# Second context attention: scores issued ahead of the turned tiles; end of the self-attention: VectorE's work in another order

## The chip, the cores and the metric

The kernel runs on one core of a Trainium2 chip. A core has five engines that run side by side, each through its own list of instructions in order: TensorE (PE) multiplies matrices into PSUM, VectorE (DVE) and ScalarE (ACT) read and write PSUM and the on-chip memory SBUF, GpSimd (POOL) works in SBUF, and SyncE (SP) starts the transfers from main memory. They meet only in semaphores. The metric is the device time of one execution in microseconds (us), the median of three runs.

## The reference, cut to what matters

A two-level transformer stack over 8 batches of 64 tokens with 256 channels (512 tokens), and a context of 256 tokens per batch:

```
x = x + xattn0(norm(x), context)     # with its own small FFN
x = x + retention(norm(x))
x = x + ffn0(norm(x))                # 8 experts, 7 of them one perturbed copy
x = x + xattn1(norm(x), ctx, ctx)    # the second context attention: 16 heads of 16
x = x + self_attn(norm(x))           # 16 heads of 64, bias by distance, causal
x = x + moe(norm(x))                 # 8 experts, top 2 of 12
```

The two parts that the change touches compute this:

```
# xattn1, per batch b:  q (64 x 256), k and v (256 x 256), 16 heads of 16
s = q @ k.T / 4;  s = where(mask == 0, -1e9, s);  p = softmax(s);  h = p @ v
x += h @ Wo + bo
# self_attn, per batch: 16 heads of 64 over 64 tokens
s = q @ k.T / 8 + bias;  causal mask;  p = softmax(s);  x += (p @ v) @ Wo
# moe: y_e = silu(x @ w1[e].T) @ w2[e].T for all 8 experts, mixed by the router's weights
```

## The kernel before

Every engine has one function, and the order of its work is written out by hand in it. All products of TensorE go through 8 PSUM banks. `job_order()` lists the jobs in TensorE's order; job number i uses bank i mod 8. Before TensorE writes a job it *claims* its bank: it waits until the reader of the job eight places earlier has released it (`claim`, `taken`). Readers wait for `finished(job)`. So moving a job in the list also changes which reader TensorE waits for.

**Second context attention.** One batch is one step i of a loop over 8 batches (plus two steps that drain it). Two batches of 16 heads' scores lie in four tiles s = 0..3 of 128 x 512. Per batch and tile: scores on TensorE (`scores_pair`, L698, two tiles at a time), `masked` on VectorE (L1700 adds the mask and takes the row maximum, L1705 negates it, result in `PR`), the exponential on ScalarE (L1128, also sums), `invert` on VectorE (L1714, reciprocal of the sums), scaling on GpSimd (L2165; ScalarE does one quarter of it, L1160), four transposes on TensorE (`turned_pair`, L624, job dPT), `transposed` on VectorE (L1721, a copy of the turned tile out of PSUM), the product with the values (`pv`, L712, job dO) and `attended` on VectorE (L1640, L1643). The projections of keys (`keys`, L543, job dK) and values (`values`, L590, job dV) of the context stand in the same loop. In step i TensorE works in two halves, tiles 0 and 1 and then tiles 2 and 3: in each it turns the tiles of batch i-1 and computes the scores of batch i; the first half ends with the keys of batch i+1 and the product of batch i-2, the second with the values of batch i. `PR` has one slot per tile s and not one per batch, so `masked(i, s)` waits until TensorE has turned tile s of batch i-1. VectorE's step has the same two halves: mask two tiles, invert the first, copy two turned tiles of batch i-1, invert the second; in the first half then `attended(i-2)`. In steps 1 and 2 VectorE also rounds weights of the self-attention (L1753), and GpSimd subtracts the rounded part in quarters (L2184) in steps 2 to 7.

Below, S01(i) is the scores of tiles 0 and 1 of batch i, S23(i) of tiles 2 and 3, T01(i) and T23(i) the transposes, K(i), V(i) and O(i) the keys, the values and the product.

**End of the self-attention.** Matrices are multiplied here as split pairs: a rounded high part and the rest as a low part (`split_matmul`, L562, three passes). There are four token tiles t = 0..3. For each: `normalised(t)` on VectorE (L1994 to L1996), transposes on TensorE (`turned`, L962), `transposed(t)` on VectorE (L2003), the product with the values (`outputs`, L976), its high part on ScalarE (`outputs`, L1343), its low part on VectorE (`low_outputs(t)`, L2012), and the output projection (`out_project(t)`, 24 instructions of L562). `add_outputs(h)` (L2017) adds the projection of two tiles to x, `norm_half` normalises it for the MoE. `round_weights(e)` and `low_weights(e)` (L1461, L1466) make the high and the low part of expert e's weights, 128 x 2048 each. TensorE's order at the end is out_project(0), turned(2), out_project(1), outputs(2), turned(3), out_project(2), outputs(3), a transpose of the normalised x (L534), out_project(3), the router's logits (L553) and the experts' first layers.

Of the kernel before, what the change touches and what calls it, by code (L numbers as in the profile page):

```python
# [48 lines left out]
ACT = mybir.ActivationFunctionType  # L49
# [35 lines left out]
def job_order():  # L85
# [115 lines left out]
    out.extend([("c2", 1, 0), ("c2", 1, 1), ("dT", 0), ("dq", 0), ("dK", 0), ("dT", 1), ("dq", 1)])  # L201
    for i in range(NB + 2):
        for s in (0, 2):
            if 0 < i <= NB:
                out.extend([("dPT", i - 1, s), ("dPT", i - 1, s + 1)])
            if i < NB:
                out.extend([("dS", i, s), ("dS", i, s + 1)])
            if s == 0 and i + 1 < NB:
                out.append(("dK", i + 1))
            if s == 0 and i > 1:  # L210
                out.append(("dO", i - 2))
            if s == 2 and i < NB:
                out.append(("dV", i))
# [54 lines left out]
def _build(nc, A, out, ctx):  # L268
# [5 lines left out]
    def S(name):  # L274
        if name not in sems:
            sems[name] = ctx.enter_context(nc.semaphore(name))
        return sems[name]
# [168 lines left out]
    def finished(eng, name):  # L446

        b, u = JOBS[name]
        eng.wait_ge(full[b], u + 1)
        return psum[:, b, :]  # L450
# [71 lines left out]
    def _(pe):  # L522
# [157 lines left out]
        def second_attention():  # L680

            def turned_pair(b, s0):
                for s in (s0, s0 + 1):
                    pe.wait_ge(S("d_scaled"), 4 * b + s + 1)
                    if s > s0:
                        pe.wait_ge(S("d_scaled_act"), 2 * b + s // 2 + 1)
                    turned_probs(("dPT", b, s), PR[:, s, :])

            def scores_pair(b, s0):
                if s0 == 0:  # L690
                    pe.wait_ge(S("d_qd_ready"), b + 1)
                    written(pe, ("dK", b))
                for s in (s0, s0 + 1):
                    claim(pe, ("dS", b, s))
                for c in range(2):
                    for s in (s0, s0 + 1):
                        at = slice(32 * s, 32 * s + 32)
                        ins = pe.matmul(bank(("dS", b, s))[:, c * SK:(c + 1) * SK], QP[at, b % 2, c, :, :],  # L698
                                        KT[at, b % 2, c, :], start=True, stop=True)
                        if c:  # L700
                            ins.then_inc(filled(("dS", b, s)), 1)

            def pv(b):
                for s in range(4):
                    written(pe, ("dPT", b, s))
                written(pe, ("dV", b))
                ps = claim(pe, ("dO", b))
                for c in range(2):
                    for kc in range(2):
                        for s in range(4):  # L710
                            j = 4 * c + s
                            ins = pe.matmul(ps[32 * s:32 * s + 32, c * P:(c + 1) * P],  # L712
                                            VB[:, b % 2, kc, 32 * j:32 * j + 32],
                                            d_turned[b % 2][:, s, c * 256 + kc * P:c * 256 + (kc + 1) * P],
                                            start=(kc == 0), stop=(kc == 1))
                ins.then_inc(filled(("dO", b)), 1)

            for i in range(NB + 2):
                for s0 in (0, 2):
                    if 0 < i <= NB:  # L720
                        turned_pair(i - 1, s0)
                    if i < NB:
                        scores_pair(i, s0)
                    if s0 == 0 and i + 1 < NB:
                        keys("d", d_wk, i + 1)
                    if s0 == 0 and i > 1:
                        pv(i - 2)
                    if s0 == 2 and i < NB:
                        values("d", d_wv, i)
# [344 lines left out]
    def _(act):  # L1074
# [10 lines left out]
        def norm(h):  # L1085

            norms[0] += 1
            act.wait_ge(S("var_ready"), norms[0])
            t = tiles[h]
            link(act.activation(lnv[:, t], mv[:, t, 1], ACT.Ln, bias=eps[:]))  # L1090
            act.activation(rstd[:, t], lnv[:, t], ACT.Exp, scale=-0.5).then_inc(S("rstd_ready"), 1)
# [245 lines left out]
        def outputs(t):  # L1337
            if t >= 2:
                finished(act, ("ewo", 0))
            for bp in range(2):  # L1340
                ps = finished(act, ("eO", t, bp)).rearrange("p (c n) -> p c n", c=8)
                at = (t % 2) * P + bp * SQ
                act.activation(e_out[0][:, :, at:at + SQ], ps, ACT.Copy).then_inc(S("e_out_high"), 1)  # L1343

        def gate_input(h):
            ps = finished(act, ("fT", h)).rearrange("p (c n) -> p c n", c=2)
            act.activation(FT[:, :, half[h]], ps, ACT.Copy)
            act.activation(x_split[0][:, :, half[h]], ps, ACT.Copy).then_inc(taken(("fT", h)), 1)
# [18 lines left out]
        e_values(3)  # L1367
        probs(3)
        outputs(2)
        norm(0)  # L1370
        outputs(3)
        gate_input(0)
        norm(1)
        gate_input(1)
        act.preload_act_table_set("silu_and_others")

        def round_weights(e):
            act.wait_ge(S(f"ld_f{e % 2}"), 16 * (e // 2 + 1))
            if e >= 3:
                finished(act, ("f2", e - 3, 1))  # L1380
            act.activation(f_split[e % 3][0], f_raw[e % 2], ACT.Copy).then_inc(S("f_w_high"), 1)

        for e in range(NE):
            if e == 1:
# [16 lines left out]
    def _(dve):  # L1401
# [56 lines left out]
        def round_weights(e):  # L1458

            dve.wait_ge(S(f"ld_f{e % 2}"), 16 * (e // 2 + 1))  # L1460
            dve.tensor_copy(f_split[e % 3][0], f_raw[e % 2]).then_inc(S("f_w_high"), 1)  # L1461
# [230 lines left out]
        def second_attention():  # L1692
# [30 lines left out]
            for i in range(NB + 2):  # L1723
                for s in (0, 2):
                    if i < NB:
                        masked(i, s)
                        masked(i, s + 1)
                        invert(i, s)
                    if 0 < i <= NB:
                        transposed(i - 1, s)  # L1730
                        transposed(i - 1, s + 1)
                    if i < NB:
                        invert(i, s + 1)
                    if s == 0 and i > 1:
                        attended("d", i - 2, 14, "xv_b")
                if i == 0:
                    link(dve.tensor_tensor(X[:], X[:], over(row("xo_b"), 4), ALU.add))
                if i in (1, 2):
                    high_part(i - 1)
# [305 lines left out]
        normalised(2)  # L2045
        shift(3)
        transposed(2)
        add_outputs(0)
        normalised(3)
        transposed(3)  # L2050
        def best_two(h):
            ps = finished(dve, ("fg", h)).rearrange("p (c n) -> p c n", c=2)
            dve.tensor_tensor(lgt[:, tiles[h], :], ps[:, :, 0:12], over(row("eb"), 2), ALU.add)\
# [9 lines left out]
                dve.tensor_tensor(f_hid[e % 2][1][:, f, :], f_act[e % 2][:, f, :],  # L2063
                                  f_hid[e % 2][0][:, f, :], ALU.subtract).then_inc(S("f_low"), 1)

        low_outputs(2)
        norm_half(0, "f_z")
        round_weights(1)
        low_weights(1)
        low_outputs(3)  # L2070
        low_input(0)
        add_outputs(1)
        statistics(1, X)
        normalise(1, X, Z, norms[0], "f_z")
# [223 lines left out]
```

## Time and profile before

| | us |
|---|---|
| median of 3 runs (587.11 to 588.45) | 588.44 |
| the profiled execution, its own time | 589.21 |
| its span, first to last instruction | 587.4 |
| TensorE busy in the span | 525.3 (89%) |
| VectorE busy | 424.0 (72%) |
| ScalarE busy | 288.4 (49%) |
| GpSimd busy | 115.0 (20%) |

The loop of the second context attention runs from about 332 us to 411 us of the span, the self-attention from there to about 491 us, and the MoE to the end. An engine's busy time counts its instructions, not its waits; in a timeline row the wait before an instruction and the engine that ended it stand in brackets. Matmuls overlap in the pipeline, so a row's duration can be longer than the distance to the next row; the distance between starts is what TensorE spends.

### The profile page before, as it was taken

What the parts mean: (1) busy time and instruction counts of PE and PEld (TensorE: products, weight loads), DVE (VectorE), ACT (ScalarE), POOL (GpSimd) and SP (SyncE); (2) the same over time, 40 slices, a digit from 0 to 9 for tenths busy, and PEclk for the clock granted to TensorE, in tenths of its full rate; (3) what the DMA queues carried; (4) which work ended last, traced back from release to release, by engine and by line L of the source; (5) the groups of instructions that cost most, each with busy time, mean ns of one, the idle gap of its engine ahead of it and who ended that gap; (6) DMA issues with size and microseconds to landing.
All of it is one profiled execution on the core that took longest, in us unless ns stands there. A gap on an engine that the chain in (4) does not pass through costs nothing.

```text
span 587.4 us, 12478 instructions
## 1 busy us (share of the span) xinstructions
PE 525.3 (89%) x4922; PEld 448.1 (76%) x4922; DVE 424.0 (72%) x1183; ACT 288.4 (49%) x587; POOL 115.0 (20%) x130
## 2 busy tenths in 40 slices
PE   5889999789799986999989998997899968999997
PEld 4668888678685765778878766775789868999997
DVE  3796888866785586464698588888797885785463
ACT  2246566622425776375332476764334313974650
POOL 0225644330001010000000288886000000000000
PEclk9969999878999997796999999999999979999999
DMA  8950000000020000400000820000020002233001
GB/s 281 416 192 3 1 2 3 2 1 1 1 73 1 1 2 1 93 1 1 3 1 1 345 85 1 2 1 2 2 74 1 2 2 73 73 96 121 0 2 37
DMA packets 8394, 29.35 MB, mean 50 GB/s; under 512 B 1808, under 2 KB 3472, under 8 KB 6032
## 3 DMA queue, kind: packets, MB, share of 16 engines
q1 hardware_dynamic: 8336, 28.55, 13.4%
q8 instruction: 40, 0.66, 0.5%
q14 instruction: 18, 0.15, 0.1%
HBM read 28.02 MB, written 0.52 MB: 49 GB/s over the span
## 4 chain that ended last, share of the span: by engine, by line
PE 67%; DVE 20%; ACT 6%; issue 4%; POOL 1%; DMA 0%; SPq 0%; DVEq 0%; ACTq 0%; POOLq 0%
PE psum L562 22%; PE psum L543 14%; PE psum L604 7%; PE psum L574 4%; DVE RC L1566 4%; PE psum L553 3%; PE psum L590 2%; PE psum L651 2%; PE psum L698 2%; DVE PR L1700 2%; ACT PR L1128 2%; PE psum L637 2%; ACT RC L1108 1%; PE psum L624 1%; PE psum L534 1%
## 5 line engine op out<-in xcount | busy, mean ns | idle before, releaser
L1108 ACT ACTIVATE RC<-BIG,nbias 128x2048 bf16<-128x2048 uint16 x31 | 62.0, 2000 | 32.2 <-DVE nbias L1514 28.5
L1566 DVE TENSOR_SCALAR RC<-BIG,cand 128x2048 bf16<-128x2048 uint16 x93 | 67.1, 777 | 0.0
L574 PEld LDWEIGHTS psum<-onesb,RC 128*128 128x128 bf16 x1488 | 43.4, 97 | 15.8 <-issue 8.4
L574 PE MATMUL psum<-onesb,RC 128*128 128x1 bf16 x1488 | 45.2, 164 | 7.6 <-DVE RC L1566 6.0
L2165 POOL TENSOR_SCALAR PR<-PR,rinv 128x256 f32<-128x256 f32 x48 | 46.5, 982 | 18.9 <-DVE rinv L1714 18.7
L1128 ACT ACTIVATE PR<-PR,nmx 128x256 f32<-128x256 f32 x64 | 32.0, 501 | 25.5 <-DVE nmx L1705 25.4
L2137 POOL TENSOR_SCALAR PR<-PR,rinv 128x256 f32<-128x256 f32 x32 | 32.6, 1030 | 50.5 <-DVE rinv L1662 50.5
L543 PE MATMUL psum<-FT,RC 128*128 128x256 f32 x128 | 31.7, 403 | 3.9 <-DVE RC L1613 2.2
L543 PE MATMUL psum<-FT,RA 128*128 128x256 f32 x112 | 31.2, 436 | 2.8 <-ACT FT L1097 2.8
L543 PE MATMUL psum<-CTX,RA 128*128 128x256 f32 x128 | 33.3, 406 | 0.0
L604 PE MATMUL psum<-RC,BIG 128*128 128x256 f32 x128 | 32.3, 406 | 0.0
L1090 ACT ACTIVATE lnv<-mv,eps 128x2 f32<-128x2 f32 x20 | 5.9, 293 | 53.3 <-DVE mv L1419 49.4
L1700 DVE CUSTOM_DVE_ANT_0 PR<-psum,RB,rany 128x256 f32<-128x256 f32 x64 | 28.4, 481 | 5.0 <-PE psum L698 5.0
L543 PEld LDWEIGHTS psum<-FT,RC 128*128 128x128 f32 x128 | 24.7, 199 | 9.2 <-DVE RC L1613 3.6
L590 PE MATMUL psum<-RA,CTX 128*128 128x256 f32 x128 | 31.4, 388 | 0.0
L543 PEld LDWEIGHTS psum<-FT,RA 128*128 128x128 f32 x112 | 23.9, 220 | 7.7 <-ACT FT L1097 4.0
L562 PE MATMUL psum<-RB_r,BIG_r 128*128 128x256 f32 x160 | 26.1, 296 | 3.9 <-DVE BIG_r L2012 3.9
L2156 POOL TENSOR_TENSOR KQV<-FV,hmask 128x128 f32<-128x128 f32 x16 | 6.2, 406 | 114.4 <-DVE FV L1779 114.4
L590 PEld LDWEIGHTS psum<-RA,CTX 128*128 128x128 f32 x128 | 24.1, 193 | 5.7 <-issue 2.7
L624 PE MATMUL psum<-ident,PR 128*128 128x128 f32 x192 | 27.6, 281 | 0.9 <-POOL PR L2165 0.9
L543 PEld LDWEIGHTS psum<-CTX,RA 128*128 128x128 f32 x128 | 24.3, 199 | 5.3 <-issue 2.3
L604 PEld LDWEIGHTS psum<-RC,BIG 128*128 128x128 f32 x128 | 25.2, 203 | 3.4
(278 smaller groups left out, 1295.7 us busy)
## 6 DMA issues: line engine op xcount, KB each, us to landing
RA<-in_fw SPq DMA_DIRECT2D x8, 1024.0 KB, 4.8
RC<-in_ffn_w SPq DMA_DIRECT2D x2, 1024.0 KB, 11.3
RA<-in_lin_w SPq DMA_DIRECT2D x2, 1024.0 KB, 18.1
CTX<-in_ctx SPq DMA_DIRECT2D x1, 1792.0 KB, 16.0
rows<-in_rows SPq DMA_DIRECT2D x1, 1674.0 KB, 7.0
RB<-in_mask SPq DMA_DIRECT2D x2, 512.0 KB, 6.3
RC<-in_eq_w SPq DMA_DIRECT2D x1, 1024.0 KB, 5.0
RC<-in_ek_w SPq DMA_DIRECT2D x1, 1024.0 KB, 7.1
```

What stands on the lines that cost most here:

```text
L543: ins = pe.matmul(ps[:, c, :], w[:, k, (c0 + c) * P:(c0 + c + 1) * P], src[:, k, tok], start=(k == 0), stop=(k == 1))
L562: ins = pe.matmul(dst, lhs(a), rhs(b), start=(first and n == 0), stop=(last and n == 2))
L574: ins = pe.matmul(ps[:, q:q + 1], smask[:, q, i * P:(i + 1) * P], onesb[:], start=(i == 0), stop=(i == 15))
L590: ins = pe.matmul(ps[:, kt, :], CTX[:, k, at:at + P], wv[:, k, :], start=(k == 0), stop=(k == 1))
L604: ins = pe.matmul(ps[:, j, :], hid[:, k, at:at + P], w2[:, k, :], start=(k == 0), stop=(k == 2 * n_f - 1))
L624: ins = pe.transpose(ps[:, i * P:(i + 1) * P], src[:, i * P:(i + 1) * P], ident[:])
L1108: act.activation(smask[:, 0, :], KEY[:, 0, :], ACT.Sign, bias=nbias[:], accum_out=signs[:])\
L1128: ins = act.activation(PR[:, r, pr * 256:(pr + 1) * 256], src[:, pr * 256:(pr + 1) * 256], ACT.Exp, bias=nmx[:, b % 2, j:j + 1], accum_out ...
L1566: dve.tensor_scalar(smask[:, q, :], key(q, phase), cand[:, q:q + 1], None, ALU.is_lt)\
L1700: ins = dve.tensor_tensor_reduce(PR[:, s, pr * 256:(pr + 1) * 256], ps[:, pr, :], d_mask[:, b, :], rany[:, b:b + 1], -3.0e38, ALU.add, ALU ...
L2137: ins = pool.tensor_scalar(at, at, rinv[:, b % 2, 2 * s + pr:2 * s + pr + 1], None, ALU.mult)
L2165: ins = pool.tensor_scalar(at, at, rinv[:, b % 2, 2 * s + pr:2 * s + pr + 1], None, ALU.mult)
```

## The change

Three edits, no arithmetic is altered:

1. Second context attention, TensorE and `job_order`: in each half of a step the scores of batch i come first and the transposes of batch i-1 second. The banks go round with the list.
2. Second context attention, VectorE: the copy of the first turned tile stands ahead of the first inversion.
3. End of the self-attention, VectorE: `normalised(3)` and `low_outputs(2)` come ahead of `transposed(3)` and `add_outputs(0)`; the high part of expert 1's weights moves from VectorE to ScalarE, after `outputs(2)` there; the low part stays on VectorE but behind `low_outputs(3)` and `low_input(0)`.

```
@@ job_order and TensorE's second_attention (the same swap in both)
     for s0 in (0, 2):
+        if i < NB:
+            scores_pair(i, s0)
         if 0 < i <= NB:
             turned_pair(i - 1, s0)
-        if i < NB:
-            scores_pair(i, s0)
@@ ScalarE
+        def round_weights(e):
+            act.wait_ge(S(f"ld_f{e % 2}"), 16 * (e // 2 + 1))
+            if e >= 3:
+                finished(act, ("f2", e - 3, 1))
+            act.activation(f_split[e % 3][0], f_raw[e % 2], ACT.Copy).then_inc(S("f_w_high"), 1)
...
         outputs(2)
+        act.wait_ge(S("f_w_high"), 1)
+        round_weights(1)
         norm(0)
         outputs(3)
@@ VectorE's second_attention
                         masked(i, s + 1)
+                    if 0 < i <= NB:
+                        transposed(i - 1, s)
+                    if i < NB:
                         invert(i, s)
                     if 0 < i <= NB:
-                        transposed(i - 1, s)
                         transposed(i - 1, s + 1)
                     if i < NB:
                         invert(i, s + 1)
@@ VectorE, end of the self-attention
         transposed(2)
+        normalised(3)
+        low_outputs(2)
+        transposed(3)
         add_outputs(0)
-        normalised(3)
-        transposed(3)
...
-        low_outputs(2)
         norm_half(0, "f_z")
-        round_weights(1)
-        low_weights(1)
         low_outputs(3)
         low_input(0)
+        low_weights(1)
         add_outputs(1)
```

TensorE in the middle of the loop, one step before: L624 turns tiles, L698 are scores, L590 values, L543 keys, L712 the product. T23(i-1), S23(i), V(i), then T01(i), S01(i+1), K(i+2), O(i-1):

```order
L624 MATMUL psum<-ident,PR 128x128 x8
L698 MATMUL psum<-KQV 128x256 x4
L590 MATMUL psum<-RA,CTX 128x256 x4
L624 MATMUL psum<-ident,PR 128x128 x8
L698 MATMUL psum<-KQV 128x256 x4
L543 MATMUL psum<-CTX,RA 128x256 x4
L712 MATMUL psum<-PT,KQV 32x128 x16
```

and the same stretch now:

```order
L698 MATMUL psum<-KQV 128x256 x4
L624 MATMUL psum<-ident,PR 128x128 x8
L590 MATMUL psum<-RA,CTX 128x256 x4
L698 MATMUL psum<-KQV 128x256 x4
L624 MATMUL psum<-ident,PR 128x128 x8
L543 MATMUL psum<-CTX,RA 128x256 x4
L712 MATMUL psum<-PT,KQV 32x128 x16
```

The scores of both halves have moved ahead of eight transposes; keys, values and products stand where they stood.

VectorE at the end of the self-attention, before, from `transposed(2)` (L2003) on: L2017 is `add_outputs`, L1994 to L1996 `normalised`, L2012 `low_outputs`, L1461 and L1466 the two parts of expert 1's weights:

```order
L2003 COPY PT<-psum 128x512 x2
L2017 TENSOR_TENSOR X<-X,psum 128x512
L1994 TENSOR_REDUCE sm<-PR 128x16
L1995 RECIPROCAL sm<-sm 128x16
L1996 TENSOR_TENSOR PR<-PR,sm 128x1024
L2003 COPY PT<-psum 128x512 x2
L2012 TENSOR_TENSOR BIG_r<-psum,BIG_r 128x8x64 x2
L1416 BN_STATS st<-X 128x6 x2
L1419 BN_AGGR mv<-st 128x2 x2
L1428 TENSOR_SCALAR Z<-X,mv,rstd 128x256 x2
L1461 CAST CTX_r<-RA 128x2048
L1466 TENSOR_TENSOR CTX_r<-RA,CTX_r 128x2048
```

and now (the lines have moved by 4, in the norms by 2; L1468 is what was L1466):

```order
L2007 COPY PT<-psum 128x512 x2
L1998 TENSOR_REDUCE sm<-PR 128x16
L1999 RECIPROCAL sm<-sm 128x16
L2000 TENSOR_TENSOR PR<-PR,sm 128x1024
L2016 TENSOR_TENSOR BIG_r<-psum,BIG_r 128x8x64 x2
L2007 COPY PT<-psum 128x512 x2
L2021 TENSOR_TENSOR X<-X,psum 128x512
L1418 BN_STATS st<-X 128x6 x2
L1421 BN_AGGR mv<-st 128x2 x2
L1430 TENSOR_SCALAR Z<-X,mv,rstd 128x256 x2
L2016 TENSOR_TENSOR BIG_r<-psum,BIG_r 128x8x64 x2
L2026 TENSOR_TENSOR FK_r<-FT,FV_r 128x2x256
```

The sum into x went from the second place to the seventh, `low_outputs(2)` came ahead of the copy of tile 3, and the cast of the weights is gone; their subtraction follows the last row shown.

## Rows read from the trace of the kernel before

**Rows 1.** Windows: us; busy us of PE, PEld, DVE, ACT, POOL; PEclk; DMA share, GB/s.
```profile
376.87:386.34 9.47, 8.95 (x80) 6.93 (x81) 7.91 (x32) 6.40 (x22) 8.65 (x11) 1.00 0.01 2
402.00:418.00 16.00, 10.07 (x109) 8.06 (x109) 10.94 (x33) 4.23 (x13) 4.25 (x5) 1.00 0.00 1
480.00:485.00 5.00, 5.00 (x31) 4.87 (x35) 4.33 (x8) 0.50 (x2) 0.00 (x0) 0.56 0.02 3
488.20:583.00 94.80, 94.73 (x651) 88.52 (x652) 57.25 (x110) 53.83 (x79) 0.00 (x0) 1.00 0.15 52
```

**Rows 2.** Timeline of TensorE, step 6: start, us, instruction, [idle before <-releaser].
```profile
386.34 1.13 PE L698 MATMUL psum<-KQV 32*128 32x256 f32 x8 [0.52 <-DVE PT L1721]
387.40 1.99 PE L543 MATMUL psum<-CTX,RA 128*128 128x256 f32 x8
389.33 1.08 PE L712 MATMUL psum<-PT,KQV 128*32 128x128 f32 x32
390.34 1.09 PE L624 MATMUL psum<-ident,PR 128*128 128x128 f32 x8
391.36 1.13 PE L698 MATMUL psum<-KQV 32*128 32x256 f32 x8
392.42 1.99 PE L590 MATMUL psum<-RA,CTX 128*128 128x256 f32 x8
394.25 1.04 PE L624 MATMUL psum<-ident,PR 128*128 128x128 f32 x8
```

**Rows 3.** Timeline of VectorE around the start of step 6.
```profile
385.40 0.17 DVE L1714 RECIPROCAL rinv<-sums 128x2 f32<-128x2 f32 x1 [0.20 <-ACT PR L1128]
385.50 1.29 DVE L1721 COPY PT<-psum 128x512 f32<-128x512 f32 x2
387.48 0.48 DVE L1700 CUSTOM_DVE_ANT_0 PR<-psum,RB,rany 128x256 f32<-128x256 f32 x1 [0.61 <-PE psum L698]
```

**Rows 4.** Timeline of TensorE: start of the loop, step 2, step 7.
```profile
336.86 1.24 PE L624 MATMUL psum<-ident,PR 128*128 128x128 f32 x8
347.43 1.13 PE L698 MATMUL psum<-KQV 32*128 32x256 f32 x8 [0.35 <-DVE PT L1721]
395.81 1.13 PE L698 MATMUL psum<-KQV 32*128 32x256 f32 x8 [0.52 <-DVE BIG L1721]
```

**Rows 5.** Timeline of VectorE in step 1, and of GpSimd for batch 5.
```profile
347.87 1.37 DVE L1753 CAST BIG_r<-RC 128x2048 fp32r<-128x2048 f32 x1
...
385.67 1.82 POOL L2165 TENSOR_SCALAR PR<-PR,rinv 128x256 f32<-128x256 f32 x2 [0.82 <-DVE rinv L1714]
```

**Rows 6.** Timeline of TensorE, end of the self-attention.
```profile
476.53 1.09 PE L962 MATMUL psum<-ident,PR 128*128 128x128 f32 x8 [2.36 <-DVE PR L1996]
479.85 0.55 PE L562 MATMUL psum<-RB_r,BIG_r 128*128 128x256 f32 x1 [2.23 <-DVE BIG_r L2012]
...
484.88 1.16 PE L976 MATMUL psum<-PT,BIG 64*64 64x64 f32 x64
...
488.27 0.36 PE L562 MATMUL psum<-RB_r,BIG_r 128*128 128x256 f32 x1 [1.65 <-DVE BIG_r L2012]
...
491.21 0.96 PE L553 MATMUL psum<-gw,FT 128*128 128x12 f32 x8
```

**Rows 7.** Timeline of VectorE, the same stretch.
```profile
472.98 0.69 DVE L2017 TENSOR_TENSOR X<-X,psum 128x512 f32<-128x512 f32 x1 [0.34 <-PE psum L562]
473.70 1.22 DVE L1994 TENSOR_REDUCE sm<-PR 128x16 f32<-128x1024 f32 x1
...
478.42 1.28 DVE L2012 TENSOR_TENSOR BIG_r<-psum,BIG_r 128x512 fp32r<-128x512 f32 x2
...
483.15 2.29 DVE L1466 TENSOR_TENSOR CTX_r<-RA,CTX_r 128x2048 fp32r<-128x2048 f32 x1
```

**Rows 8.** Timeline of ScalarE, the same stretch, and the next expert's weights.
```profile
474.26 1.08 ACT L1343 ACTIVATE BIG_r<-psum 128x512 fp32r<-128x512 f32 x2 [1.85 <-PE psum L976]
...
503.28 1.90 ACT L1381 ACTIVATE RB_r<-RA 128x2048 fp32r<-128x2048 f32 x1
```

More of the change, by code:

```diff
@@ L203, in job_order @@
         for s in (0, 2):
+            if i < NB:
+                out.extend([("dS", i, s), ("dS", i, s + 1)])
             if 0 < i <= NB:
                 out.extend([("dPT", i - 1, s), ("dPT", i - 1, s + 1)])
-            if i < NB:
-                out.extend([("dS", i, s), ("dS", i, s + 1)])
             if s == 0 and i + 1 < NB:
@@ L719, in second_attention @@
                 for s0 in (0, 2):
+                    if i < NB:
+                        scores_pair(i, s0)
                     if 0 < i <= NB:
                         turned_pair(i - 1, s0)
-                    if i < NB:
-                        scores_pair(i, s0)
                     if s0 == 0 and i + 1 < NB:
@@ L1375, in _ @@
         act.preload_act_table_set("silu_and_others")
[L1377 to L1381, printed above, removed]
         for e in range(NE):
@@ L1727, in second_attention @@
                         masked(i, s + 1)
+                    if 0 < i <= NB:
+                        transposed(i - 1, s)
+                    if i < NB:
                         invert(i, s)
                     if 0 < i <= NB:
-                        transposed(i - 1, s)
                         transposed(i - 1, s + 1)
```

## The prediction

> **What bounds the kernel now.** I read the windows first, then the timelines of the two stretches that the change touches, TensorE ahead of the engine that it waits for.
>
> In the loop one step takes 9.47 us (386.34 to 395.81), and in the window of that length TensorE is busy 8.95 us at a granted clock of 1.00, VectorE 7.91 and GpSimd 8.65 [rows 1, 2, 4]. Steps repeat to a hundredth: S01(5) stands at 376.87, S01(6) at 386.34, S01(7) at 395.81. The missing 0.52 us is one wait of TensorE, ahead of S01, for a VectorE copy (L1721) [rows 2]. Its cause is the rotation of the banks: a step has 11 jobs, the bank of the second tile of S01(i) was that of the first tile of T23(i-2), and VectorE copies that tile only after it has masked S23(i-1) and waited 0.20 us for the exponential [rows 3]. VectorE in turn waits 0.61 us for S01 [rows 3]. So the limit is a ring: TensorE runs S, K, O, T, S without a gap (6.08 us), then VectorE masks, waits, copies (3.39 us); 6.08 + 3.39 = 9.47.
>
> At the end of the self-attention TensorE waits 2.36 us ahead of turned(3) and 2.23 us ahead of out_project(2), both for VectorE [rows 6]. The first is `normalised(3)`, which stands behind `add_outputs(0)` and its wait; the second `low_outputs(2)`, which stands behind `transposed(3)` [rows 7]. The out_project(2) that follows takes 479.85 to 484.88 = 5.03 us, the same 24 instructions in out_project(3) 488.27 to 491.21 = 2.94 us [rows 6]; in 480 to 485 the granted clock is 0.56 on average, so it ran mostly at 1.2 GHz instead of 2.4 [rows 1]. From 488.2 to 583 TensorE is busy 94.73 of 94.80 us at 1.00 [rows 1]: whatever brings out_project(3) forward brings the end forward by as much.
>
> **The loop, part by part.** Prices of TensorE's jobs, start to start [rows 2]: S 1.06, K 1.93, O 1.01, T 1.02, V 1.83. No job is added, so a step costs 2 x 1.06 + 1.93 + 1.01 + 2 x 1.02 + 1.83 = 8.94 if nothing waits. Does something wait? Take S01(i) at 0. Then T01(i-1) starts at 1.06, K at 2.08, O at 4.01, S23 at 5.02, T23 at 6.08, V at 7.10, the next S01 at 8.94.
> - VectorE: `masked(i,0)` needs S01 and now also the first tile of T01: 1.06 + 0.51 + 0.1 of signalling = 1.66, where it had 1.14 before. The pair takes 2.1 (two of 1.05), then copy 0.63, inversion, copy, inversion (1.45 in all; the 0.20 wait goes, since a copy covers the exponential), `attended` 0.95. That ends at 6.2, while S23 and the first tile of T23 are there at 6.7: VectorE waits 0.5, masks until 8.8, copies until 10.2, and is wanted again at 8.94 + 1.66 = 10.6. It has some 0.9 us of air per step.
> - Banks in the new rotation: S01(i+1) at 8.94 needs the second tile of T01(i-1) copied (5.1); K(i+2) at 11.0 needs S23(i) masked (8.8); T23 at 6.08 needs S01(i) masked (3.8); O(i-1) at 12.95 needs the copies of T23(i-1) (10.2). The smallest reserve is 2.2 us; before, S01 had less than none.
> - GpSimd: one scaling of a half tile is 0.91 us (two in 1.82) [rows 5]. Scale(i,0) starts at about 4.7 and scale(i,1) ends at 7.4; T01(i) wants them at 10.0. Scale(i,2) starts 9.7 and scale(i,3) ends, behind the next batch's diagonal, at 13.2; T23(i) wants it at 15.0. In the two batches with two low parts GpSimd's work is 8.65 of 8.94 us [rows 1]; reserve about 1 us, and it does not pile up.
> - The two casts of 1.37 us in steps 1 and 2 [rows 5] leave VectorE about 2 us behind in step 3, inside the 2.2 us of reserve; its own step of 7.91 to 8.1 us then catches up 0.85 a step.
>
> So TensorE bounds steps 2 to 6 at 8.94. Before, S01(2) to S01(7) took 395.81 - 347.43 = 48.38 us [rows 4], now 5 x 8.94 = 44.7: gain 3.7. The start: V(0) ends at 336.86 [rows 4]; from there S01(1), T01(0), K(2), S23(1), T23(0), V(1) = 1.06 + 1.02 + 1.93 + 1.06 + 1.02 + 1.83 = 7.92, S01(2) at 344.8 instead of 347.4: gain 2.6 (S01(1) no longer stands behind T01(0), and S23(1) no longer behind the wait for the fourth scaled tile). The drain: from S01(7) on the chain goes through VectorE, which starts 0.53 later, saves two waits of 0.20, and inverts tile 2 one copy (0.63) later, so GpSimd scales the last tile 0.8 later; part of it lies behind the copies. I take a loss of 0.1 (bounds 0 and 0.8). Loop: 3.7 + 2.6 - 0.1 = 6.2. A switch between tile shapes of the array may shift each of 16 half-steps by 0.05 either way (the keys take 1.93 ahead of O, the values 1.83 ahead of T [rows 2]): 0.8 both ways. I take 6.1.
>
> **The end of the self-attention.** `normalised(3)` starts behind the copy of tile 2, at 472.65 instead of 473.70 [rows 7]: -1.05, so turned(3) starts at 475.48. `low_outputs(2)` follows at 475.43 and takes 1.24 (two in 1.28); ScalarE's high part is ready at 475.34 [rows 8]. It ends at 476.67, out_project(2) starts 0.19 later as before, at 476.85 instead of 479.85: 3.0 us. `transposed(3)` is done at 477.9 and `add_outputs(0)` at 478.6; outputs(3), which waits for both, comes at 479.8. ScalarE's rounding of expert 1 costs 1.90 us [rows 8] and lies from 475.4 to 477.3, where ScalarE had nothing until the norm, now wanted at 479.6: free. Without that cover it would delay outputs(3)'s high part. The low part, 2.29 us [rows 7], lies on VectorE under out_project(3); it lets `add_outputs(1)` start about 0.1 late, which the next transpose does not feel, since 5 us of logits and first layers stand ahead of it. The load of expert 3 is issued after it, 0.9 us later against the rest, with about 20 us until it is wanted.
>
> What is new is the clock. TensorE's idle time ahead of out_project(2) falls from 2.36 and 2.23 to 1.3 and 0.3 us. From 402 to 418 TensorE was busy only 10.07 of 16 us, and the clock stayed 1.00 [rows 1]. So I price out_project(2) at 2.97 instead of 5.03: 2.1 us more (bounds 0 and 2.1). outputs(3) then starts at 479.82, and from it to out_project(3) it is 488.27 - 484.88 = 3.39 as before [rows 6]: 483.2 instead of 488.27. Gain 5.1.
>
> One rule speaks against this. Rows 1 show the loop, which goes round the banks and waits 0.5 us a step, at 1.00. The Trainium skill (TensorE: Matmul & The Clock Gate, "A second HAM failure mode: psum-queue depth-cycling") says that short idles between groups of matmuls, from going round the PSUM banks, make the clock swing between its two levels. By that rule the loop would be partly at 1.2 GHz already, and out_project(2) would stay slow, gain 3.0 instead of 5.1; the trace contradicts the first half, so I do not go by it.
>
> **Sum.** 6.1 + 5.1 = 11.2 us. The profiled execution had 589.21 (span 587.4 and 1.8 around it): 578.0. The median shown, 588.44, is 0.77 lower: 577.2. About 0.3% (1.8 us) is what a measurement here can tell from no change.
>
> **Rivals.**
> 1. *The low clock stays at the end of the self-attention.* For it: the fall came in just this stretch, and 1.3 us idle, 1.1 busy, 0.3 idle is still a thin spell; against: the window from 402 to 418. The gain there is 3.0: 579.3. The skill's sentence above would also have it so.
> 2. *VectorE or GpSimd bounds the loop.* The mask now waits for a turned tile (0.53 later in each half). If nothing covers that, VectorE's step is 8.1 + 2 x 0.53 = 9.16 us; five steps (48.38 / 5 = 9.68 each before) gain 5 x (9.68 - 9.16) = 2.6 instead of 3.7, and if GpSimd's 8.65 gets its old waits back, nothing, with the start's 2.6 left. Taken together the loop gives about 3.5: 579.8. For it: both engines are within 1 us of TensorE; against: the reserves above.
> 3. *Slower: the ring closes on the turned tiles.* If VectorE lags by more than the 2.2 us of reserve, T23 waits for the bank of S01(i), and `masked(i,2)` behind it for T23; then scores, first turned tile and signal (1.06 + 0.53 + 0.2 = 1.8) stand in VectorE's chain in each half: 8.1 + 3.6 = 11.7 us a step. It decides in step 3, where my lag is 2.0 to 2.1, so it is near; but once past the casts VectorE regains 0.85 a step and the ring opens. It would need to hold for all 7 steps: 7 x 2.2 = 15 us lost, 5.1 gained back: 598. If held for two steps only, it costs 4 and the forecast becomes 581.
> 4. *The end of the self-attention keeps its length*: something else, such as the high part on ScalarE behind the rounding, comes last ahead of out_project(3). Only the loop gains: 582.3.
>
> **Chances.** Forecast 0.60, its own range 575.6 to 578.6 (0.8 of shapes, 0.8 of the drain and of waits that I priced at nothing). Rival 1 0.13, rival 2 0.14, rival 4 0.05, rival 3 0.04 for the full ring, and 0.04 for no change within 1.8 us through mixtures of them. So faster 0.92, same 0.04, slower 0.04. The range 575.4 to 581.5 leaves out rivals 3 and 4 and the rare mixtures.
>
> **What the new profile would show.** S01 to S01 in the loop about 8.94 us, with no wait of L698 on a VectorE copy; `masked` waiting 0.5 us once a step, on the transposes; S01(2) near 344.8 and S01(7) near 389.6. At the end, by distance: turned(3) to out_project(2) 1.4 instead of 3.3, out_project(2) 3.0 long at clock 1.00, the ScalarE cast in a gap. I am wrong if TensorE waits on L2165 or on the copies inside the loop, if a step stays above 9.2, or if the windows of the self-attention's end still show a clock under 0.9.

## The result and the profile after

| | before | changed |
|---|---|---|
| median, first comparison (4 runs each), us | 588.07 (587.11 to 588.45) | 573.87 (567.76 to 578.56) |
| mean of all runs made in the study, us | 586.4 (582.2 to 591.9, 57 runs) | 575.4 (567.8 to 578.8, 17 runs) |
| profiled execution / its span, us | 589.21 / 587.4 | 578.02 / 576.2 |

The ratio of the first comparison is 0.9691 with a 95% interval of 0.9645 to 0.9737. It sets the two longer runs of the changed kernel apart as disturbed, and so rests on 567.76, 569.72 and a fifth run of 571.83 us; later comparisons of the same program gave 0.9869 (0.9820 to 0.9918) and 0.9834 (0.9787 to 0.9881). The two profiled executions differ by 11.2 us, the means of all runs by 11.0, or 1.9%.

TensorE in the changed kernel, timeline in the columns of [rows 2]: V(0) and S01(1), S01(2), then step 5 whole, S01(7), and O(7) at the end of the drain.

```profile
334.01 1.99 PE L590 MATMUL psum<-RA,CTX 128*128 128x256 f32 x8
335.93 1.13 PE L698 MATMUL psum<-KQV 32*128 32x256 f32 x8
...
343.74 1.13 PE L698 MATMUL psum<-KQV 32*128 32x256 f32 x8
...
369.67 1.13 PE L698 MATMUL psum<-KQV 32*128 32x256 f32 x8
370.73 1.09 PE L624 MATMUL psum<-ident,PR 128*128 128x128 f32 x8
371.66 1.89 PE L543 MATMUL psum<-CTX,RA 128*128 128x256 f32 x8
373.48 1.08 PE L712 MATMUL psum<-BIG,KQV 128*32 128x128 f32 x32
374.49 1.13 PE L698 MATMUL psum<-KQV 32*128 32x256 f32 x8
375.56 1.09 PE L624 MATMUL psum<-ident,PR 128*128 128x128 f32 x8
376.49 1.89 PE L590 MATMUL psum<-RA,CTX 128*128 128x256 f32 x8
378.31 1.13 PE L698 MATMUL psum<-KQV 32*128 32x256 f32 x8
...
386.95 1.13 PE L698 MATMUL psum<-KQV 32*128 32x256 f32 x8
...
400.63 1.08 PE L712 MATMUL psum<-BIG,KQV 128*32 128x128 f32 x32 [1.11 <-DVE BIG L1723]
```

No row of step 5 has a wait in brackets. 369.67 to 378.31 is 8.64 us where the kernel before took 9.47 [rows 2, 4], and S01(2) to S01(7) is 43.21 us, five times 8.64, instead of 48.38. The job prices are the distances between the starts: S 1.06, T 0.93, K 1.82, O 1.01, S 1.07, T 0.93, V 1.82.

Windows of the changed kernel, columns as in [rows 1]: step 5, the search ahead of the loop, the start of the self-attention, its end.

```profile
369.67:378.31 8.64, 8.64 (x82) 6.71 (x81) 8.40 (x35) 6.88 (x24) 8.24 (x10) 1.00 0.00 0
...
262.00:278.00 16.00, 14.92 (x183) 13.57 (x180) 8.18 (x37) 9.17 (x16) 0.00 (x0) 0.68 0.00 1
404.00:418.00 14.00, 11.12 (x64) 10.38 (x63) 11.18 (x20) 3.72 (x9) 0.00 (x0) 0.76 0.01 1
...
470.00:475.00 5.00, 4.81 (x95) 4.40 (x93) 4.02 (x10) 1.72 (x4) 0.00 (x0) 1.00 0.01 3
```

TensorE is busy all of step 5, but VectorE is close behind with 8.40 of 8.64 us. Its timeline there shows how the mask meets the first turned tile:

```profile
378.42 0.69 DVE L1723 COPY PT<-psum 128x512 f32<-128x512 f32 x1
...
380.18 0.48 DVE L1702 CUSTOM_DVE_ANT_0 PR<-psum,RB,rany 128x256 f32<-128x256 f32 x1 [0.26 <-PE psum L624]
```

Over all 64 calls the mask waits 1.2 us in sum, 0.9 of it for the transposes. A group of the profile's page, columns: busy, mean ns of one, idle before:

```profile
L1702 DVE CUSTOM_DVE_ANT_0 PR<-psum,RB,rany 128x256 f32<-128x256 f32 x64 | 28.3, 480 | 1.2 <-PE psum L624 0.9
```

TensorE at the end of the self-attention, answering to [rows 6]:

```profile
467.03 1.16 PE L976 MATMUL psum<-PT,BIG 64*64 64x64 f32 x64
469.35 1.10 PE L962 MATMUL psum<-ident,PR 128*128 128x128 f32 x8 [1.16 <-DVE PR L2000]
470.64 0.36 PE L562 MATMUL psum<-RB_r,BIG_r 128*128 128x256 f32 x1 [0.19 <-DVE BIG_r L2016]
...
473.68 1.16 PE L976 MATMUL psum<-PT,BIG 64*64 64x64 f32 x64
...
477.07 0.36 PE L562 MATMUL psum<-RB_r,BIG_r 128*128 128x256 f32 x1 [1.65 <-DVE BIG_r L2016]
...
480.02 0.96 PE L553 MATMUL psum<-gw,FT 128*128 128x12 f32 x8
```

The waits of 2.36 and 2.23 us are 1.16 and 0.19, and out_project(2) takes 470.64 to 473.68 = 3.04 us instead of 5.03, at a clock of 1.00. VectorE and then ScalarE in the same stretch, answering to [rows 7] and [rows 8]:

```profile
469.21 1.28 DVE L2016 TENSOR_TENSOR BIG_r<-psum,BIG_r 128x512 fp32r<-128x512 f32 x2
470.41 1.28 DVE L2007 COPY PT<-psum 128x512 f32<-128x512 f32 x2
471.61 0.68 DVE L2021 TENSOR_TENSOR X<-X,psum 128x512 f32<-128x512 f32 x1
...
477.66 2.28 DVE L1468 TENSOR_TENSOR CTX_r<-RA,CTX_r 128x2048 fp32r<-128x2048 f32 x1
```

```profile
469.26 1.92 ACT L1349 ACTIVATE CTX_r<-RA 128x2048 fp32r<-128x2048 f32 x1
473.39 0.29 ACT L1090 ACTIVATE lnv<-mv,eps 128x2 f32<-128x2 f32 x1 [2.22 <-DVE mv L1421]
```

ScalarE's cast lies in a gap, with 2.22 us still free behind it, and VectorE's low part starts once out_project(3) runs.

**Where the 11.2 us come from**, start to start of the same instructions:

| stretch | before | changed | gain | predicted |
|---|---|---|---|---|
| V(0) to S01(2) | 12.41 | 9.73 | 2.7 | 2.6 |
| S01(2) to S01(7) | 48.38 | 43.21 | 5.2 | 3.7 |
| S01(7) to O(7) | 13.51 | 13.68 | -0.2 | -0.1 |
| outputs(2) to out_project(3) | 15.27 | 10.04 | 5.2 | 5.1 |
| sum | | | 12.9 | 11.2 (with 0.1 off for shapes) |

The sum is 1.7 more than the difference of the two profiles, because of stretches that the change doesn't touch. The changed kernel's execution was 1.0 ahead when the loop began, and lost 2.6 at the start of the self-attention, where the window from 404 to 418 shows a clock of 0.76. The kernel before ran the same instructions at 1.00, in [rows 1] up to 418 us and in its window from 412.7 to 426.7.

### The profile page after: what moved, and what is told of

It is laid out like the page before. It is cut to its first block, busy times and chain, and to the rows that moved or that the text cites. A ratio compares the mean times of both kernels' runs of the same rounds, so it can differ in the third digit from the quotient of the medians.

```text
span 576.2 us, 12478 instructions
## 1 busy us (share of the span) xinstructions
PE 524.1 (91%) x4922; PEld 446.8 (78%) x4922; DVE 421.8 (73%) x1182; ACT 289.5 (50%) x588; POOL 115.0 (20%) x130
## 4 chain that ended last, share of the span: by engine, by line
PE 74%; DVE 18%; ACT 5%; issue 3%; DMA 0%; DVEq 0%; SPq 0%; ACTq 0%
PE psum L562 22%; PE psum L543 16%; PE psum L604 7%; PE psum L590 5%; DVE RC L1568 4%; PE psum L574 4%; PE psum L553 3%; PE psum L624 3%; PE psum L698 3%; PE psum L651 2%; PE psum L637 2%; PE psum L773 2%; ACT RC L1108 1%; PE psum L712 1%; PE psum L534 1%
## 5 line engine op out<-in xcount | busy, mean ns | idle before, releaser
L543 PE MATMUL psum<-FT,RC 128*128 128x256 f32 x128 | 31.6, 401 | 3.6 <-DVE RC L1615 2.2
L543 PE MATMUL psum<-FT,RA 128*128 128x256 f32 x112 | 30.8, 432 | 2.8 <-ACT FT L1097 2.8
L543 PE MATMUL psum<-CTX,RA 128*128 128x256 f32 x128 | 32.7, 401 | 0.0
L543 PEld LDWEIGHTS psum<-FT,RC 128*128 128x128 f32 x128 | 24.5, 198 | 8.8 <-DVE RC L1615 3.6
L590 PE MATMUL psum<-RA,CTX 128*128 128x256 f32 x128 | 30.5, 381 | 0.0
L543 PEld LDWEIGHTS psum<-FT,RA 128*128 128x128 f32 x112 | 23.7, 218 | 7.6 <-ACT FT L1097 4.0
L624 PE MATMUL psum<-ident,PR 128*128 128x128 f32 x192 | 28.4, 284 | 0.5 <-POOL PR L2168 0.5
L624 PEld LDWEIGHTS psum<-ident,PR 128*128 128x128 f32 x192 | 22.4, 145 | 7.6 <-issue 3.6
L543 PEld LDWEIGHTS psum<-CTX,RA 128*128 128x128 f32 x128 | 24.4, 199 | 3.3 <-issue 0.3
L590 PEld LDWEIGHTS psum<-RA,CTX 128*128 128x128 f32 x128 | 24.0, 192 | 3.4 <-issue 0.3
```

The costliest lines, as they stand in the source:

```text
L543: ins = pe.matmul(ps[:, c, :], w[:, k, (c0 + c) * P:(c0 + c + 1) * P], src[:, k, tok], start=(k == 0), stop=(k == 1))
L590: ins = pe.matmul(ps[:, kt, :], CTX[:, k, at:at + P], wv[:, k, :], start=(k == 0), stop=(k == 1))
L624: ins = pe.transpose(ps[:, i * P:(i + 1) * P], src[:, i * P:(i + 1) * P], ident[:])
```

## The experiments

**1. Is the low clock at the start of the self-attention part of the change?** The changed kernel again, with no edit.

> The changed kernel once more, for the spread of its times and for a profile that may fall in one of its shorter executions. Theory A (clock elsewhere): the time that goes beyond 11.2 us (7.7 us of loop and 5.2 us of the end, less what the low clock takes at the start of the self-attention) is TensorE's granted clock in stretches that the change does not touch; then times keep coming in lumps between 567 and 579, the order of instructions being the same, and a profile of a short one shows the same steps of 8.64 us in the loop and 10.0 us from outputs(2) to out_project(3), with fewer us at 1.2 GHz in all (about 44 of them instead of 65). Theory B (work saved): a short execution has shorter stretches at the same clock in the two changed places, 8 us in sum.

Measured: median 577.54 (572.31 to 578.84, 6 runs), ratio 0.9869 (0.9820 to 0.9918). The loop's step and the end read as above to 0.02 us. The same windows in its profile, of an execution of 572.31 us:

```profile
262.00:278.00 16.00, 14.85 (x173) 13.36 (x174) 9.38 (x47) 9.52 (x15) 0.00 (x0) 0.89 0.01 2
404.00:418.00 14.00, 12.59 (x104) 12.22 (x102) 12.11 (x15) 5.66 (x11) 0.00 (x0) 1.00 0.01 2
```

The same program, and both windows differ: 1.00 instead of 0.76, and 0.89 instead of 0.68. So the change alone doesn't set the clock's fall at the start of the self-attention, and the time varies with it. Of the nine profiles without fillers (see 4) five show such a fall between 400 and 420 us (changed, e2, e4, e5, e6), four don't (before, e1, e3, e9); e5 has the old order of scores and transposes. Each run comes with its span and its mean granted clock. With two levels, the time at 1.2 GHz is span x 2 x (1 - clock). For the three profiles so far, before, changed, changed again:

```profile
core 0: 587.4 us, clock 0.944
```
```profile
core 0: 576.2 us, clock 0.943
```
```profile
core 0: 570.5 us, clock 0.955
```

That is 65.8, 65.7 and 51.3 us at the lower level. Over the 17 runs of the changed kernel this low time goes from 44 to 66 us, and a straight line through them gives 550.6 + 0.41 us for each us of it (correlation 0.89); the two short runs of the first comparison are the ones with 44. Over 52 runs of the kernel before it goes from 55 to 76, mean 62.6, and the time from 582.2 to 591.9; the line there rises by 0.31 us for each us (correlation 0.77).

**2. Each stretch alone.** Loop only (edits 1 and 2); end only (edit 3); TensorE's order only (edit 1, VectorE as before).

```
e2:  with the edits of job_order, TensorE's and VectorE's second_attention; end as before
e3:  with the edits of ScalarE and of VectorE's end; loop as before
e4:  job_order and TensorE as changed, VectorE's loop back:
-                    if 0 < i <= NB:
-                        transposed(i - 1, s)
                     if i < NB:
                         invert(i, s)
                     if 0 < i <= NB:
+                        transposed(i - 1, s)
                         transposed(i - 1, s + 1)
```

> Edits 1 and 2 alone (the loop), the end of the self-attention as before. Theory A: steps of 8.64 us from the second on, S01 of the last batch to the last product as in the changed kernel; 7.7 us less in the loop, so 580.4 from 588.1, give or take the lumps of the clock (some 2 to 5 us each way), and the two waits of 2.4 and 2.2 us at the end are there again. Theory B: the loop gives more than 10 us at an equal clock.

> Edit 3 alone (VectorE's order at the end of the self-attention and the rounding on ScalarE), the loop as before. Theory A: from outputs(2) to out_project(3) 10.0 us instead of 15.3; 5.2 us less, 582.9 from 588.1, apart from the lumps of the clock. Theory B: 8 us or more at an equal clock. If out_project(2) still ran at 1.2 GHz (my first rival) the gain is 3.0: 585.1.

> Edit 1 alone (TensorE's scores first), VectorE's copies behind the inversion as before, end as before. If TensorE alone bounds the new loop, VectorE's 0.2 us of waiting twice a step is hidden: steps of 8.64 us and the same time as with edits 1 and 2. If VectorE is near the bound, its step of 7.9 + 0.4 us of waits leaves it behind the turned tiles and the step is 8.7 to 9.0 us, 0.5 to 2.5 us more in all.

| | mean (range, 12 runs) | against before, 586.3 | ratio | mean low time |
|---|---|---|---|---|
| loop only | 580.7 (576.8 to 584.4) | -5.6 | 0.9925 (0.9886 to 0.9964) | 66.4 |
| end only | 581.5 (578.2 to 585.2) | -4.8 | 0.9931 (0.9894 to 0.9968) | 59.2 |
| TensorE's order only | 582.3 (578.9 to 584.8) | -4.0 | 0.9930 (0.9891 to 0.9969) | 65.9 |

The end alone gives its 5.2 within the error. The loop's 7.7 shows as 5.6, with 3.8 us more at the lower level than the mean of before; at 0.3 to 0.4 each that is 1.1 to 1.5 of the 2.1 missing. TensorE's order alone has the steady steps of 8.64 us too, but not the whole gain. Its S01(2), V(3), S01(7) and O(7) on TensorE, and a VectorE row of step 3:

```profile
343.65 1.13 PE L698 MATMUL psum<-KQV 32*128 32x256 f32 x8
...
360.04 1.99 PE L590 MATMUL psum<-RA,CTX 128*128 128x256 f32 x8 [0.46 <-DVE PT L1721]
...
387.89 1.13 PE L698 MATMUL psum<-KQV 32*128 32x256 f32 x8
...
402.41 1.08 PE L712 MATMUL psum<-BIG,KQV 128*32 128x128 f32 x32 [1.58 <-DVE BIG L1721]
```
```profile
359.20 0.17 DVE L1714 RECIPROCAL rinv<-sums 128x2 f32<-128x2 f32 x1 [0.20 <-ACT PR L1128]
```

S01(2) to S01(7) takes 44.24 us and not 43.21: the steps are 8.76, 9.56 and three times 8.64. Without edit 2 VectorE waits 0.20 us for the exponential ahead of an inversion in nearly each half; behind its two long casts it is then about 0.9 us later than in the changed kernel, and TensorE waits 0.46 us for it in step 3. The drain takes 14.52 us where the changed kernel takes 13.68. So edit 2 is worth 1.9 us of the loop's 7.7 in these profiles, and 1.6 in the means (582.3 against 580.7, a difference about as large as its uncertainty). The second of the two cases in the expectation came true. The end without edit 3 also tells what the clock does there. The loop-only kernel, out_project(2) and what follows it:

```profile
471.33 0.55 PE L562 MATMUL psum<-RB_r,BIG_r 128*128 128x256 f32 x1 [2.23 <-DVE BIG_r L2014]
476.71 1.46 PE L976 MATMUL psum<-PT,BIG 64*64 64x64 f32 x64
```

Again 5.38 us. In the profiles of all four kernels with the old end and no fillers (before, e2, e4, e5) out_project(2) takes 5.03 to 5.39 us; in the five with the new end and no fillers (changed, e1, e3, e6, e9) it takes 3.03 or 3.04. e10, with the old end and fillers elsewhere, has 4.43. This low spell comes back in each profiled execution of the old end, so the 2.0 us for it belong to the change.

**3. Why is a step 8.64 and not 8.94?** T, K and V use the whole array, S and O only 32 of its rows or columns. The old order T S V T S K O has six borders a step between the two kinds, the new order S T K O S T V has four. Either each border costs something, or only a whole-array job with part-array jobs on both sides is dearer: in the old order these are the T between O and S and the K between S and O, in the new order none. O goes ahead of K, once in the old order and once in the new:

```
 for s0 in (0, 2):   # job_order and TensorE alike
-    if s0 == 0 and i + 1 < NB:
-        keys("d", d_wk, i + 1)
     if s0 == 0 and i > 1:
         pv(i - 2)
+    if s0 == 0 and i + 1 < NB:
+        keys("d", d_wk, i + 1)
```

> The kernel before with O(i-2) ahead of K(i+1) on TensorE. My prices were taken from a row in which T, S, K, O, T, S, V changes 6 times a step between jobs on the whole array (T, K, V) and on parts of it (S, O). Theory S (each change costs about 0.15 us, whatever the jobs): here 4 changes, TensorE's work per step 8.95 - 0.3 = 8.65; the step, which is the ring through VectorE, falls from 9.47 to about 9.3. Rival K (the keys are cheaper in the changed kernel because a VectorE copy no longer runs beside them): nothing moves, 9.47.

> The changed kernel with O(i-2) ahead of K(i+1): S, T, O, K, S, T, V has 6 changes again. Theory S: the step goes back from 8.64 to 8.8 to 8.95 us, with TensorE still without a wait. Rival K: it stays at 8.64.

Old order with O first (587.1 us, one run), TensorE:

```profile
373.06 1.13 PE L698 MATMUL psum<-KQV 32*128 32x256 f32 x8 [0.49 <-DVE BIG L1721]
374.12 1.08 PE L712 MATMUL psum<-BIG,KQV 128*32 128x128 f32 x32
375.13 1.99 PE L543 MATMUL psum<-CTX,RA 128*128 128x256 f32 x8
376.96 1.04 PE L624 MATMUL psum<-ident,PR 128*128 128x128 f32 x8
```

New order with O first (572.59 us, one run):

```profile
365.19 1.13 PE L698 MATMUL psum<-KQV 32*128 32x256 f32 x8
366.25 1.09 PE L624 MATMUL psum<-ident,PR 128*128 128x128 f32 x8
367.27 1.08 PE L712 MATMUL psum<-BIG,KQV 128*32 128x128 f32 x32
368.29 1.99 PE L543 MATMUL psum<-CTX,RA 128*128 128x256 f32 x8
370.21 1.13 PE L698 MATMUL psum<-KQV 32*128 32x256 f32 x8
371.27 1.09 PE L624 MATMUL psum<-ident,PR 128*128 128x128 f32 x8
372.20 1.89 PE L590 MATMUL psum<-RA,CTX 128*128 128x256 f32 x8
374.02 1.13 PE L698 MATMUL psum<-KQV 32*128 32x256 f32 x8
```

In the first, K between O and T costs 375.13 to 376.96 = 1.83, where it cost 1.93 between S and O [rows 2]. In the second, T between S and O costs 1.02 and T between S and V 0.93, in one step; K between O and S costs 1.92. The step shown is 8.83, as a price for each border would have it; steps 2 and 4 take 9.18, with a wait of 0.27 us in the row of O. The old order with O first still waits 0.49 us for the copy at each step (9.44 instead of 9.47), so the ring there isn't a matter of K or O.

These rows don't part the two readings, since none of them has a whole-array job on both sides of another. The drain of the changed kernel has one, V(7) between T23(6) and T01(7):

```profile
392.04 1.89 PE L590 MATMUL psum<-RA,CTX 128*128 128x256 f32 x8
393.77 0.64 PE L624 MATMUL psum<-ident,PR 128*128 128x128 f32 x4
```

It costs 1.73, as in the profiles of e1, e2, e4, e6, e7 and e9. K and V are the same form, so their price is 1.73 with no part-array neighbour, 1.82 or 1.83 with one on either side, and 1.92 or 1.93 with two (V(0) between S and S: 334.01 to 335.93). T is 0.93 with one and 1.02 with two, S 1.06 to 1.07 and O 1.01 to 1.02 everywhere. So each border costs 0.09 to 0.10 us, less than the 0.15 of the expectation. Two borders less make 8.64 of 8.83. The other 0.11 of the predicted 8.94 was never spent: the T between V and S has one border, but was priced at 1.02 like the T between O and S. Such a T has no row without a wait behind it in the old order, so its 0.93 is inferred. Rows of the steady loop with no wait on either side fit these prices; the T between K and S in the old order with O first (1.12) has 0.08 us of idle time behind it that its row doesn't list, and T23(0) of the changed kernel (1.11) stays unexplained. A wait ahead of V makes it dearer as well (e4, 360.04 to 361.97: 1.93). What in the array causes the price stays open.

**4. Can the low time be taken out?** TensorE gets work that nobody reads, in places where it waits: transposes of the identity into a bank already claimed.

```
+        def warm(ps, n):
+            for _ in range(n):
+                pe.transpose(ps[:, 384:512], ident[:], ident[:])
@@ start of the self-attention (e7, and all below)
+            if h == 0: warm(claim(pe, ("eT", 0)), 10)
+            if (n, h) == ("eq", 0): warm(claim(pe, ("eq", 0, 0)), 10)
@@ e8, e11 and, on the kernel before, e10: searches, first attention, retention
-        search()
+        search(22)                       # fillers ahead of its products
+                        search(9 if (i, s) == (7, 1) else 0)
+                    search(7 if i == 7 else 0)
+                if i == NB: warm(claim(pe, ("aO", i - 1)), 13)
+            warm(ps, {0: 7, 3: 28}.get(t, 0))
@@ e12: also
-        search(22)
+        search(26)
+        warm(claim(pe, ("cr", 0)), 7)
```

> The changed kernel with 10 transposes of the identity ahead of the wait for the first transposed input of the self-attention and 10 ahead of its first projection, into PSUM banks that TensorE has claimed already; nothing reads them. Theory A (the clock falls where TensorE waits): no low clock between 400 and 420 us in any profile, where the changed kernel's profile had 6.8 us of it in one execution and none in another; the longest executions become shorter by up to 3 us, the shortest stay. If the fall has nothing to do with the waits, it is still there in some profile and the times do not move.

> The same with fillers also in six of TensorE's waits of 1 to 3.7 us in the earlier stages (first search step 22, three search steps in the first attention 9, 7 and 13, retention 7 and 28 transposes). Theory A: the us at 1.2 GHz fall from 51 to 65 in all to under 40, and the times fall by some 5 us or more and spread less. Rival (the clock follows something else, or the fillers delay what they stand ahead of): the low us stay above 50, and the time is the same or longer.

> The changed kernel a third time, beside the next two. Theory A (12.9 us of work saved in the two places: 7.7 and 5.2; the rest is where the clock falls in each execution): between 568 and 579, mean near 575, 11 us under the mean of the kernel before. If the first result (18 us) were the change's own gain, the mean is near 569.

> The kernel before with the fillers of e8_warm_all. Theory A: the fillers take away most of the low clock in the earlier stages, but not the 6.8 us at the end of the self-attention, whose waits are not filled here. Some 7 us less than the kernel before: 577 to 582, and 11 to 13 us more than e11. If the change itself gave 18 us, it is 18 more than e11.

> The changed kernel with the same fillers, e8 again: 566 to 570, spread under 4 us.

> As e11, with 7 more transposes ahead of the router's wait (0.97 us, after which the clock fell for 10 us in e8) and 4 more ahead of the first search. Theory A: the spell near 258 to 270 us shortens or goes, 1 to 4 us less than e11. Rival (that spell follows the search's narrow matmuls, which load weights more than they multiply, and not the wait): no change within 1 us.

| | mean (range, runs) | ratio to before | low time, mean |
|---|---|---|---|
| e9, changed, a third time | 575.9 (572.8 to 578.6, 6) | 0.9834 (0.9787 to 0.9881) | 62.8 |
| e7, fillers at the self-attention | 572.5 (567.8 to 575.9, 6) | 0.9788 (0.9730 to 0.9846) | 53.9 |
| e8, fillers in more places | 568.0 (566.2 to 569.6, 6) | 0.9718 (0.9679 to 0.9757) | 36.8 |
| e11, the same again | 567.7 (563.8 to 569.8, 6) | 0.9698 (0.9660 to 0.9737) | 35.5 |
| e10, e8's fillers on the kernel before | 580.5 (579.2 to 582.7, 7) | 0.9902 (0.9866 to 0.9937) | 43.2 |
| e12, more of them | 566.1 (564.9 to 567.9, 6) | 0.9651 (0.9613 to 0.9689) | 30.5 |

With fillers at the start of the self-attention (e7, e8, e10, e11, e12) no profile shows a low clock between 400 and 420 us, against five of nine without. Two of the five have one just ahead of the fillers, in the drain of the loop: e10 from 388 to 400 us and e12 from 384 to 396, at 0.86 each. So the fillers' effect at this one place is likely, not shown; that they lower the total is shown by the table. The profiled executions of e11 and e12 had 23.6 and 34.0 us at the lower level.

The fillers of e8 and e11 take 40% of the low time (60.4 to 36.1 us) and 7.5 us (575.4 to 567.9) off the changed kernel, and 31% (62.6 to 43.2) and 5.9 us off the kernel before, though TensorE does more work. The spread of the changed kernel is 6 us over these 12 runs, where it was 11 over 17; e11 alone has 6, not the 4 expected. Between the two kernels with the same fillers the difference is 580.5 - 567.7 = 12.8 us, give or take some 2, against 12.9 from the four stretches. Their low time differs by 7.7 us, little more than the 6.8 us at the lower level that the kernel before has at the end of the self-attention, so the rest of the program is nearly alike in the two. e12 has the lowest mean, 9.3 below the changed kernel and 20.3 below the kernel before. It lies 1.7 below e8 and e11, a step about as small as a run's uncertainty. The reason expected for it isn't shown: the low spell near 260 us didn't go, the clock in the profile of e12 is 0.86 from 258 to 270 us, and in that of e11 0.86 from 254 to 266.

## Why the prediction was right and where it failed

**Right: the mechanism of the loop.** The wait of 0.52 us is gone, no new one stands in its place, and the start and the drain came within 0.1 us each. Rivals 2 and 3 did not happen: no step shows TensorE waiting, although VectorE's 8.40 us a step is more than the 8.1 that I took. The reserve of VectorE behind the two casts was as thin as rival 3 feared: e4, 0.9 us later there, has the wait. The mask waits 1.2 us in the whole loop, not 0.5 in each step.

**Wrong in size: "a step costs ... 8.94 if nothing waits"** (its terms add to 8.93). All prices came from jobs as they stood in the old order, where K stood between S and O, and the only T that could be priced between O and S, each with two borders. In the new order each has one: T costs 0.93 and not 1.02 (twice), K 1.82 and not 1.93, and the step 8.64. I had the hint, K 1.93 and V 1.83 for the same eight instructions, and put it down as 0.8 either way. Five steps gained 5.2 instead of 3.7; the loop 7.7 instead of 6.1.

**Right: the end of the self-attention,** term by term: 3.2 us less of waits for the 3.0 predicted (outputs(2) to out_project(2) is 3.61 us, 6.85 before; turned(3) to out_project(2) 1.29, 3.32 before, 1.4 predicted), 2.0 of clock for 2.1 (3.04 for 5.03), ScalarE's cast at no price. Rivals 1 and 4 did not happen. The rule of the Trainium skill that spoke for rival 1 (TensorE: Matmul & The Clock Gate, "A second HAM failure mode: psum-queue depth-cycling") did not decide here: the loop before, with its 0.5 us idle each step, was at 1.00, and so was out_project(2) behind idles of 1.16 and 0.19 us. It isn't refuted either. Behind idles of 2.36 and 2.23 us the clock did fall, and in e10 the same old loop had a low spell in its step 1, behind a wait of 0.94 us, where V(1) takes 3.34 us and not 1.83 (TensorE):

```profile
335.06 3.55 PE L596 MATMUL psum<-RA,CTX 128*128 128x256 f32 x8
338.40 1.21 PE L630 MATMUL psum<-ident,PR 128*128 128x128 f32 x8
```

From 340 to 388 us that loop was at 1.00 again, with its wait in each step.

**The step that failed: "The median shown, 588.44, is 0.77 lower: 577.2",** and the range built on it. It took all that lies outside the two stretches as fixed, since three runs lay within 1.4 us. It isn't: the time at the lower clock differs between executions of one program, by 22 us for the changed kernel, and at 0.41 us each that is 9 us of time. The forecast of 577.2 is 1.8 above the mean of 17 runs, but 7 of the 17 and the median of the first four, 573.87, lie under my low end of 575.4. Of the 3.3 us between 577.2 and that median 1.7 are the prices of the jobs (12.9 for 11.2): with 12.9 the forecast would have been 575.5, just inside the range. The rest is the low time, 44 us in two of the four runs. A range should have had a term for it, which the windows of before offered: the stretch of 262 to 278, not touched by the change, was at 0.68. The mean gain of 11.0 is in turn less than 12.9. By my estimate this is low time too: the change takes away 6.8 us of it (the kernel before from 475 to 485 us, clock 0.66), but the mean fell only from 62.6 to 60.4 us, so 4.6 us came back elsewhere, and at 0.41 each that is 1.9 us. One place is the start of the self-attention, in one of the three profiles of the changed program. That the mean gain, 11.0, came so near to the 11.2 of the forecast is thus in part luck: the gain priced 1.7 too small and the low time taken as fixed stand against each other.

What stays open: why one execution takes one set of low spells and the next another, and why the first comparison, with 44 us in two of its runs, fell so far from later ones (none of the 12 later runs had under 51).

## What to carry to other kernels

Price a moved job by a row in which its neighbours are those that it will have; where only others exist, take the cheapest and the dearest row of that form as bounds. When an edit of one engine's order seems to add nothing in the steady steps, look at the first and last steps too: edit 2 earned its 1.9 us there. Before an engine's clock is taken as given, work out from span and mean clock how long each run spent at the lower level: two kernels can only be compared where this is alike, and a range from a few runs that happen to agree is too narrow. A wait of TensorE is then worth more than its length, and filling it with work that nobody reads can pay.

## What the runs showed of the hardware

Each border between a job on the whole array and one on 32 rows or columns cost 0.09 to 0.10 us, in the distance of the whole-array job: eight 128x256 products took 1.73, 1.82 and 1.92 us with none, one and two such neighbours, eight transposes 0.93 and 1.02 with one and two. An execution spent 24 to 76 us at 1.2 GHz (fillers included), and identical programs differed in how much and where. The 24 products of out_project(2) behind idles of about 2.3 and 2.1 to 2.2 us took 4.43 to 5.39 us in all five profiles of the old end, and 3.03 or 3.04 behind idles of 1.2 and 0.2 in the profiles of the new end. Each microsecond less at 1.2 GHz went with about 0.3 to 0.4 us less of time.
